# A tower of scan blocks, attention and a slot mixture: the betas of layers 1 to 3 out of other tiles in steps 2 and 3, and GpSimd's first two bias adds in step 0

## The chip, the cores and the metric

One Trainium2 chip, and one of its cores: the kernel is a single program on core 0. The metric is device microseconds of one launch; lower is better. The kernel before ran three times, and one more launch was profiled.

## What is computed

A small language model "tower" over 8 x 256 tokens of width D = 192. Only the first stage matters here, four layers of a selective-scan block:

```python
x = embedding[tokens] + pos_enc
for l in range(4):                              # L = 4
    h  = layernorm(x) * ln_g[l] + ln_b[l]
    u, v = split(h @ Win[l].T + b_in[l])        # 192 + 192 columns
    uc = dwconv_causal(u, convw[l]) + convb[l]  # 4 taps
    delta, Bm, Cm = softplus(uc @ wd.T + bd), uc @ wB.T + bB, uc @ wC.T + bC
    y = sum_over_state(scan(exp(-delta), uc * Bm) * Cm)   # one number a token
    x = x + ((y * sigmoid(v)) @ Wout[l].T + bout[l])
```

A gated linear attention (one block) and a two-level soft mixture of 8 x 4 experts follow. They are not touched, except that some of their tiles lie where the change puts early weights.

The layernorm's `ln_b` is not added to the rows. It goes through the input projection: the product of `Win[l]` with `ln_b[l]` is a column of 384 numbers ("the betas" of layer l), added to the bias `b_in[l]` in the tile `pc` (column `UB`, three pieces of 128). ScalarE uses this sum as the bias of the activations that write `u` and `sig` of that layer.

## The kernel before

The 2,048 tokens lie in the tile `X` as 16 groups of 128. A chunk is 512 tokens (4 groups), so a layer has 4 chunks, and the tower is a loop of `STEPS = 16` steps and two more to drain. Step i starts chunk i (layer i//4, chunk i%4) and ends older ones: it is a pipeline written out by hand, with one queue of instructions for each engine, and semaphores between them. Each engine works strictly in the order of its own code. Of step i:

- TensorE (from line 988): the products `u` of chunk i (`MM[0]` and `MM[1]`, `five` each, from L185), the transposes of chunk i+1 (`pe_tr`, L936), the product for v (`MM[2]`), the sums over the state of chunk i-2 (`sums`, L970), its output projection (`outs`), and then four products of `z` weights for chunk i-1 (`BZ`, `ZA`, `BA`, `CA`). The fifth, `CB`, waits for ScalarE's `dec` of chunk i-1, since it writes the bank that `dec` reads.
- ScalarE: `u` (L544), first tap `uc` (L548), `sig` (L559, L562), `hhi` (`act_hi`, L432), the cast `sghi` (L571), `y` (L580), the cast `uchi` (L585, waits for the convolution), weights rounded for the next layer (`act_w`, L444 and L447), `dec` (L601), and then `act_ln(i+2)`: `xn` (L416), which waits for GpSimd's `nb`.
- VectorE: three taps for each of two halves (L826, six instructions, "the convolution"), `hlo`/`hhi` (L636), the residual of chunk i-2 (L848), the layernorm statistics of chunk i+2 (L624, L629), `inp` (L864), the scan (L873), `hc` (L883). In steps 0 and 1 `place` (L793) adds the positions to a chunk of `X`.
- GpSimd: low halves of `sig` (`low_gate`, L301 and L303) and of `uc` (`low_conv`, L312 and L317), the reciprocal root of the layernorm (`pool_rs`: `ve` L274, `nm` L276, `rs` L277, `nb` L279), and `add_bout` (L324), which adds the output bias to a chunk of `X`.

What the change touches:

- `early_u(l)` says where the input weights of layers 1 to 3 are put early, for the betas alone. Before: layer 1 in `hc[:, 0]`, layer 2 in `hc[:, 1]`, layer 3 in `xn2`. VectorE writes `hc[:, 0]` in step 1, so those betas must be read by then. SyncE sends the three loads at line 212.
- `pe_beta(pe, l, n)` (L943) is two matmuls of one column. Layer 0's betas go to `TP[0]`, those of layers 1 to 3 into `OP[0]`, all nine columns in step 1, between `CA` and `CB`.
- `add_beta` (L229) on VectorE adds them to `pc`: once, in step 1, between the scan and `hc` of chunk 0.
- `outs(0)` waits for this add, since it writes `OP[0]`.
- GpSimd adds the bias to chunks 0 and 1 at the end of its step 1; from step 2 it adds chunk i at the end of step i.

In the code's words, the order of GpSimd's first steps is

```python
if i == 0:
    low_conv(0); pool_rs(2); low_gate(0)
if i == 1:
    pool_rs(3); low_conv(1); low_gate(1); add_bout(0); add_bout(1)
```

Of the kernel before, what the change touches and what calls it, by code (L numbers as in the profile page):

```python
# [11 lines left out]
P = 128  # L12
B, S, D, LAYERS, KC, V = 8, 256, 192, 4, 4, 8000
T = B * S
NT = T // P
H2 = 2
DH = D // H2
DB = D - P
PH = (P, DB)
# [29 lines left out]
def blocks(nc, A, out, keep):  # L49

    with ExitStack() as ctx:
        at = [0]

        def sb(name, shape, dt=F32):
            size = 4
            for n in shape[1:]:
                size *= n
            t = nc.alloc_sbuf_tensor_at(name, shape, dt, offset=at[0])
            at[0] += (size + 31) // 32 * 32
            return t  # L60
# [67 lines left out]
        fg = sb("fg", [P, 2, BPC, 1 + S])  # L128
        second["z"] = at[0]
        eqk = sb("eqk", [P, 2, CH])  # L130
        cum = sb("cum", [P, BPC, 1 + S])
        qk = sb("qk", [P, CH])
        ast = sb("ast", [P, BPC, 3, P])
# [16 lines left out]
        h2lo = sb("h2lo", [P, CH], F32R)  # L150
        assert at[0] <= 229368
        top = at[0]
        for k, n in widths:
            at[0] = second[k]
            whi[k].append(sb(f"whi_{k}1", [P, H2, n], F32R))
            wlo[k].append(sb(f"wlo_{k}1", [P, H2, n], F32R))
            assert at[0] <= {"u": top, "z": second["z"] + 4 * (2 * CH + BPC * (1 + S) + CH + BPC * 3 * P), "o": second["o"] + 4 * H2 * AW}[k]
# [37 lines left out]
        def early_u(l):  # L195

            n = wst["u"].shape[2]
            flat = xn2[:].rearrange("p t d -> p (t d)") if l == 3 else hc[:, l - 1].rearrange("p h s -> p (h s)")
            return flat[:, 0:H2 * n].rearrange("p (h c) -> p h c", h=H2)

        @block.sync
        def _(sp):
# [23 lines left out]
        def add_beta(dv, l0, l1, bank):  # L226

            ub = pc[:, l0:l1, 0, UB:UB + 3]
            return dv.tensor_tensor(ub, bank[:, 0:3 * (l1 - l0)].rearrange("p (l n) -> p l n", n=3), ub, ALU.add)  # L229
# [17 lines left out]
        def _(pl):  # L247
# [78 lines left out]
            for i in range(STEPS):  # L326
                if i == 0:
                    low_conv(0)
                    pool_rs(2)
                    low_gate(0)  # L330
                if i == 9:
                    pl.memset(iavg[:, 0:P], 0.0).then_inc(s["pl_f"], 1)
                    pl.wait_ge(s["pl_f"], 1)
                    pl.affine_select(out=iavg[:, 0:P], in_=iavg[:, 0:P], compare_op=ALU.not_equal, fill=1.0, base=0,
                                     pattern=[[-1, P]], channel_multiplier=1).then_inc(s["pl_f"], 1)
                    pl.wait_ge(s["pl_f"], 2)
                    avg = iavg[:, P:]
                    pl.memset(avg, 1.0 / MN).then_inc(s["pl_f"], 1)
                    pl.wait_ge(s["pl_f"], 3)
                    pl.affine_select(out=avg, in_=avg, compare_op=ALU.is_ge, fill=0.0, base=0,  # L340
                                     pattern=[[-MN, NS // MN]], channel_multiplier=1).then_inc(s["pl_f"], 1)
                    pl.wait_ge(s["pl_f"], 4)
                    pl.affine_select(out=avg, in_=avg, compare_op=ALU.is_ge, fill=0.0, base=MN - 1,
                                     pattern=[[MN, NS // MN]], channel_multiplier=-1).then_inc(s["pl_f"], 1)
                if i == 1:
                    pool_rs(3)
                    pl.wait_ge(s["pl_nb"], 4)
                    low_conv(1)
                    low_gate(1)
                    add_bout(0)  # L350
                    add_bout(1)
                elif i >= 2:
                    low_gate(i)
                    low_conv(i)
                    add_bout(i)
            pl.wait_ge(s["dv_phi"], 2)
            pl.tensor_tensor(rz1[:, 1:2], rz1[:, 0:1], mhalf[:, 0:1], ALU.pow).then_inc(s["pl_f"], 1)
            def clamp(a):

# [164 lines left out]
        def _(ac):  # L524
# [8 lines left out]
            for i in range(STEPS + 2):  # L533
# [74 lines left out]
                    ac.wait_ge(s["ld_aw"], 16)  # L608
                    ac.copy(awhi[:], awst[:]).then_inc(s["ac_aw"], 1)
                if i == STEPS:  # L610
                    ac.wait_ge(s["pe_ph"], 3)
                    for h in range(H2):
                        ac.copy(phihi[:, h, :], OP[0][:, h * NS:(h + 1) * NS]).then_inc(s["ac_phi"], 1)

# [154 lines left out]
        def _(dv):  # L769
# [45 lines left out]
            for i in range(STEPS + 2):  # L815
# [39 lines left out]
                if 1 <= i <= STEPS:  # L855
# [18 lines left out]
                    dv.wait_ge(s["dv_scan"], k + 1)  # L874
                    if k >= 2:
                        dv.wait_ge(s["pe_y"], k - 1)
                    if k == 0:
                        dv.wait_ge(s["pe_ph"], 2)
                        add_beta(dv, 1, LAYERS, OP[0]).then_inc(s["dv_phi"], 1)
                    for h in range(H2):  # L880
                        dv.wait_ge(s["pe_c"], 2 * k + h + 1)
                        r = slice(0, PH[h])
# [56 lines left out]
        def pe_beta(pe, l, n):  # L939
            for h in range(H2):  # L940
                w = early_u(l)[0:PH[h], h, (UA, UV, VA)[n]] if l else wst["u"][0:PH[h], h, (UA, UV, VA)[n]]
                at_ = OP[0][:, 3 * (l - 1) + n:3 * (l - 1) + n + 1] if l else TP[0][:, n:n + 1]
                r = pe.matmul(at_, w, pc[0:PH[h], l, h, B_:B_ + 1],  # L943
                              start=(h == 0), stop=(h == 1))
            return r

        @block.tensor
        def _(pe):
# [25 lines left out]
            def outs(k, tiles):  # L974
                pe.wait_ge(s["dv_sglo"], 2 * (k + 1))
                pe.wait_ge(s["lo_wo"], k // NC + 1)
                if k == 0:
                    pe.wait_ge(s["dv_phi"], 1)
                if k == STEPS - 1:
                    pe.wait_ge(s["dv_phi"], 5)  # L980
                for t in tiles:
                    if k >= 1 and t % 2 == 0:
                        pe.wait_ge(s["dv_x"], TPC * (k - 1) + t + 2)
                    r = five(pe, OP[t // 2][:, (t % 2) * D:(t % 2 + 1) * D], whi["o"][k // NC % 2], wlo["o"][k // NC % 2], slice(0, D),
                             sghi[:, k % 3], sglo[:, k % 3], slice(t * P, (t + 1) * P), rows=True)
                    if t % 2:
                        r.then_inc(s["pe_o"], 1)

            for i in range(STEPS + 2):
# [10 lines left out]
                    five(pe, MM[1][:], *wu, UV, *x).then_inc(s["pe_u"], 1)  # L1000
                if i == STEPS:
                    outs(i - 2, range(TPC))
                if 2 <= i <= STEPS:
                    pe_tr(pe, i + 1)
                if i < STEPS:
# [17 lines left out]
                if 1 <= i <= STEPS:  # L1023
# [16 lines left out]
                    if i < STEPS:  # L1040
                        pe.wait_ge(s["ac_sig"], 2 * i + 2)
                    five(pe, MM[2][:], *z, CA, *x).then_inc(s["pe_c"], 1)
                    if i == 1:
                        pe.wait_ge(s["ld_c"], 16 * LAYERS)
                        for j in range(1, LAYERS):
                            for n in range(3):
                                r = pe_beta(pe, j, n)
                        r.then_inc(s["pe_ph"], 1)
                    pe.wait_ge(s["ac_dec"], 2 * k + 2)
                    five(pe, MM[3][0:DB, :], *z, CB, *x).then_inc(s["pe_c"], 1)  # L1050
                    if i == STEPS:
                        pe.wait_ge(s["dv_x"], TPC * (STEPS - 2) + 2)
                        pe.wait_ge(s["dv_phi"], 3)
                        for h in range(H2):
                            r = pe.transpose(OP[0][:, h * NS:(h + 1) * NS], slots1[:, h * P:(h + 1) * P], ident[:])
                        r.then_inc(s["pe_ph"], 1)
# [900 lines left out]
```

## Time and profile before

| what | value |
|---|---|
| median of 3 runs | 684.01 us (683.05 to 684.18) |
| the profiled execution | 684.82 us, of which 683.1 us are its span |
| TensorE busy | 615.9 us (90% of the span) |
| VectorE busy | 453.3 us (66%) |
| ScalarE busy | 371.1 us (54%) |
| GpSimd busy | 291.6 us (43%) |
| granted TensorE clock, mean | 0.990 |

The span runs from the first to the last instruction of one execution. The busy shares are averages over stages that differ: the tower takes the first part of the span (its first steps, which the change touches, lie below 95 us), and the experts the last. A busy share says little of what holds up a stage; the chain of work that ended last and the idle time before an instruction say it.

### The profile page before, as it was taken

Reading aid. Unit: us, or ns where it says so; the run is one execution under the profiler, and the core shown is the slowest. Engines: PE = TensorE matmul, PEld = TensorE weight load, DVE = VectorE, ACT = ScalarE, POOL = GpSimd, SP = SyncE. Lnnn points to the kernel's source line nnn. Section 1 sums busy time; section 2 is a strip of 40 time slices with the busy share of each in tenths; the row PEclk is TensorE's granted clock in tenths of the full one; section 3 lists DMA queues with packets and bytes.
Section 4 is the critical chain, followed back from the end, with each engine's and each line's share of the span. In section 5 each row is a group of like instructions: output and inputs, shape, how many; then the busy total and the mean of one; then the engine's idle time right before and its main releaser. Section 6 shows DMA issues by size and latency. Waiting matters only on the chain.

```text
span 683.1 us, 11919 instructions
## 1 busy us (share of the span) xinstructions
PE 615.9 (90%) x4270; PEld 537.1 (79%) x4270; DVE 453.3 (66%) x1069; ACT 371.1 (54%) x944; POOL 291.6 (43%) x286
## 2 busy tenths in 40 slices
PE   4898889998999999988878887988999999999997
PEld 4676767777777777777878787657888999999997
DVE  6889999899889988866756555455776333333334
ACT  2765766667677766356647887454665322222220
POOL 7866667677876666746654221121000011111110
PEclk9989999999999999999999999999999999999999
DMA  3900011001100000000002000254200699999973
GB/s 86 279 5 13 0 30 36 12 1 30 36 13 3 4 1 1 0 1 1 1 1 71 0 1 1 71 139 165 91 2 1 204 292 327 301 317 324 332 233 110
DMA packets 24498, 60.41 MB, mean 88 GB/s; under 512 B 5544, under 2 KB 13088, under 8 KB 24440
## 3 DMA queue, kind: packets, MB, share of 16 engines
q1 hardware_dynamic: 20048, 54.88, 24.8%
q0 software_dynamic: 4128, 4.57, 3.1%
q8 instruction: 34, 0.56, 0.3%
q10 hardware_dynamic: 264, 0.20, 0.1%
q14 instruction: 24, 0.20, 0.1%
HBM read 54.88 MB, written 1.57 MB: 83 GB/s over the span
## 4 chain that ended last, share of the span: by engine, by line
PE 41%; DVE 21%; ACT 15%; POOL 12%; issue 8%; DMA 1%; DVEq 0%; POOLq 0%; ACTq 0%
PE mm L1840 8%; PE op L1858 7%; DVE uc L826 5%; PE mm L1846 5%; PE mm L185 5%; ACT xn L416 4%; POOL nb L279 3%; DVE X L848 2%; POOL rs L277 2%; ACT uc L548 2%; ACT u L544 2%; PE op L1826 1%; DVE YN L1589 1%; PE op L185 1%; PE op L1828 1%
## 5 line engine op out<-in xcount | busy, mean ns | idle before, releaser
L1685 DVE SCALAR_TENSOR_TENSOR ac<-mm,b1b,gl 128x128 f32<-128x128 f32 x128 | 36.1, 345 | 90.0 <-ACT gl L1552 90.0
L826 DVE SCALAR_TENSOR_TENSOR uc<-u,pc,uc 128x512 f32<-128x512 f32 (+1 forms) x96 | 81.6, 864 | 21.0 <-ACT uc L548 18.7
L1455 POOL DMA_DIRECT2D oall<-osb x30 | 20.9, 696 | 174.9 <-DVE osb L1677 174.9
L1552 ACT ACTIVATE gl<-mm,b1b 128x128 f32<-128x128 f32 x128 | 36.6, 368 | 97.6 <-PE mm L1846 97.6
L416 ACT ACTIVATE xn<-X,nb,rs 128x192 f32<-128x192 f32 x80 | 37.2, 536 | 74.8 <-POOL nb L279 74.8
L185 PE MATMUL mm<-uchi,whi_z 128*128 128x512 f32 (+1 forms) x160 | 64.4, 403 | 4.3 <-ACT dec L601 4.3
L185 PE MATMUL mm<-uchi,wlo_z 128*128 128x512 f32 (+1 forms) x160 | 63.6, 398 | 0.0
L1840 PE MATMUL mm<-sl2T,w1b 128*128 128x128 f32 x512 | 62.5, 275 | 0.0
L1840 PEld LDWEIGHTS mm<-sl2T,w1b 128*128 128x128 f32 x512 | 61.2, 192 | 0.2
L1858 PE MATMUL op<-w2b,ac 128*128 128x192 f32 x256 | 50.2, 339 | 0.2 <-DVE ac L1685 0.2
L301 POOL TENSOR_TENSOR sglo<-sig,sghi 128x512 fp32r<-128x512 f32 x16 | 22.0, 1373 | 56.1 <-ACT sghi L571 56.0
L1858 PEld LDWEIGHTS op<-w2b,ac 128*128 128x128 f32 x256 | 40.7, 189 | 4.3 <-DVE ac L1685 0.7
L185 PE MATMUL mm<-hhi,whi_u 128*128 128x512 f32 x96 | 40.5, 422 | 3.3 <-DVE hhi L636 2.2
L185 PEld LDWEIGHTS mm<-uchi,whi_z 128*128 128x128 f32 (+1 forms) x160 | 28.5, 178 | 13.1 <-ACT dec L601 5.1
L185 PE MATMUL mm<-hhi,wlo_u 128*128 128x512 f32 x96 | 38.7, 403 | 0.0
L936 PE MATMUL tp<-ident,xn 128*128 128x128 f32 (+1 forms) x160 | 21.7, 279 | 17.5 <-ACT xn L416 17.4
L324 POOL TENSOR_TENSOR X<-X,bout 128x768 f32<-128x768 f32 x16 | 36.7, 2297 | 1.2
L1846 PE MATMUL mm<-sl2T,w1b 64*128 64x128 f32 x512 | 37.2, 285 | 0.0
L873 DVE TENSOR_TENSOR_SCAN hs<-dec,inp 128x1028 f32<-128x1028 f32 x16 | 36.8, 2300 | 0.6
L936 PEld LDWEIGHTS tp<-ident,xn 128*128 128x128 f32 (+1 forms) x160 | 16.6, 126 | 24.8 <-ACT xn L416 24.6
L185 PEld LDWEIGHTS mm<-uchi,wlo_z 128*128 128x128 f32 (+1 forms) x160 | 28.5, 178 | 9.2 <-issue 0.4
L1846 PEld LDWEIGHTS mm<-sl2T,w1b 64*128 64x128 f32 x512 | 31.1, 187 | 3.9
(295 smaller groups left out, 1714.9 us busy)
## 6 DMA issues: line engine op xcount, KB each, us to landing
w1b<-w SPq DMA_DIRECT2D x32, 768.0 KB, 8.5
w2b<-w SPq DMA_DIRECT2D x32, 384.0 KB, 4.7
wsl<-wsl SPq DMA_DIRECT2D x8, 576.0 KB
b2b<-b SPq DMA_DIRECT2D x32, 96.0 KB, 6.8
oall<-osb POOLq DMA_DIRECT2D x30, 96.0 KB, 7.3
wst_z<-wz SPq DMA_DIRECT2D x4, 576.0 KB, 3.9
wst_u<-wu SPq DMA_DIRECT2D x4, 384.0 KB, 3.6
out<-X SPq DMA_DIRECT2D x8, 192.0 KB, 1.9
```

What stands on the lines that cost most here:

```text
L185: r = pe.matmul(dst, x if rows else w, w if rows else x, start=(n == 0), stop=(n == 4))
L301: pl.tensor_tensor(lo, sig[p][:, 0, :], hi[:, 0, :].bitcast(F32), ALU.subtract).then_inc(s["dv_sglo"], 1)
L324: pl.tensor_tensor(xx, xx, bout[:].unsqueeze(1).broadcast_to([P, TPC, D]), ALU.add).then_inc(s["bou"], 1)
L416: ac.activation(xn[:, j % 2, t, :], X[:, TPC * c + t, :], ACT.Identity, bias=nb[:, j % 2, t:t + 1], scale=rs[:, j % 2, t:t + 1]).then_inc( ...
L826: dv.scalar_tensor_tensor(out=o, in0=u[r, p, h, :, k:k + S], scalar=pc[r, l, h, W1 + k - 1:W1 + k], in1=o, op0=ALU.mult, op1=ALU.add).then ...
L873: dv.tensor_tensor_scan(flat(hs), flat(dec), flat(inp), 0.0, ALU.mult, ALU.add).then_inc(s["dv_scan"], 1)
L936: r = pe.transpose(TP[h][0:PH[h], t * P:(t + 1) * P], xn[:, j % 2, t, h * P:h * P + PH[h]], ident[:])
L1552: ac.activation(gl[:, n % 2, c, :], MM[2 * (n % 2) + 1][:, c * P:(c + 1) * P], ACT.Gelu_apprx_tanh, bias=b1b[:, k, HID // P + c:HID // P + ...
L1685: dv.scalar_tensor_tensor(out=ac2[:, n % 2, c, :], in0=MM[2 * (n % 2)][:, c * P:(c + 1) * P], scalar=b1b[:, k, c:c + 1], in1=gl[:, n % 2, ...
L1840: pe.matmul(MM[2 * (n % 2) + half][:, cs], w1b[n][:, half * HID + c * P:half * HID + (c + 1) * P], x[:, 0], start=(c == 0), stop=False)
L1846: r = pe.matmul(MM[2 * (n % 2) + half][:, cs], w1b[n][rows, 2 * HID + c * P:2 * HID + (c + 1) * P], x[rows, 1], start=False, stop=(c == HI ...
L1858: r = pe.matmul(OP[n % 2][:, 0:D], ac2[:, n % 2, c, :], w2b[n][:, c, :], start=(c == 0), stop=(c == 3))
```

## The change

The early weights of layers 1 and 2 move from `hc` to `ast` and to a new tile `wst3`. The betas of layers 1 and 2 are worked out in step 2 and those of layer 3 in step 3, into `TP[0]`; TensorE waits there until VectorE has read `TP[0]` for `hlo`. VectorE adds them in two pieces, ahead of `hc` of chunks 1 and 2, and TensorE waits for each add ahead of the next transposes, which write `TP[0]`. `outs(0)` waits for nothing of it any more. GpSimd adds the bias to chunks 0 and 1 in step 0, after `low_gate(0)`. The other lines count semaphores that have one more event.

```diff
         eqk = sb("eqk", [P, 2, CH])
+        third = at[0]
         cum = sb("cum", [P, BPC, 1 + S])
...
+        at[0] = third
+        wst3 = sb("wst3", [P, 3 * 256])
...
         def early_u(l):
             n = wst["u"].shape[2]
-            flat = xn2[:].rearrange("p t d -> p (t d)") if l == 3 else hc[:, l - 1].rearrange("p h s -> p (h s)")
-            return flat[:, 0:H2 * n].rearrange("p (h c) -> p h c", h=H2)
+            return (None, ast[:].rearrange("p b n s -> p (b n s)"), wst3, xn2[:].rearrange("p t d -> p (t d)"))[l][:, 0:H2 * n].rearrange("p (h c) -> p h c", h=H2)
...
                     pool_rs(2)
                     low_gate(0)
+                    add_bout(0)
+                    add_bout(1)
...
                     low_conv(1)
                     low_gate(1)
-                    add_bout(0)
-                    add_bout(1)
...
-                    if k == 0:
-                        dv.wait_ge(s["pe_ph"], 2)
-                        add_beta(dv, 1, LAYERS, OP[0]).then_inc(s["dv_phi"], 1)
+                    if 1 <= k <= 2:
+                        dv.wait_ge(s["pe_ph"], k + 1)
+                        add_beta(dv, 1 if k == 1 else 3, 3 if k == 1 else LAYERS, TP[0]).then_inc(s["dv_phi"], 1)
...
-                at_ = OP[0][:, 3 * (l - 1) + n:3 * (l - 1) + n + 1] if l else TP[0][:, n:n + 1]
-                r = pe.matmul(at_, w, pc[0:PH[h], l, h, B_:B_ + 1],
+                m = n + (3 if l == 2 else 0)
+                r = pe.matmul(TP[0][:, m:m + 1], w, pc[0:PH[h], l, h, B_:B_ + 1],
...
-                if k == 0:
-                    pe.wait_ge(s["dv_phi"], 1)
...
+                if 3 <= i <= 4:
+                    pe.wait_ge(s["dv_phi"], i - 2)
                 if 2 <= i <= STEPS:
                     pe_tr(pe, i + 1)
...
-                    if i == 1:
+                    if 2 <= i <= 3:
                         pe.wait_ge(s["ld_c"], 16 * LAYERS)
-                        for j in range(1, LAYERS):
+                        pe.wait_ge(s["dv_hlo"], 2 * (i + 2))
+                        for j in (1, 2) if i == 2 else (3,):
                             for n in range(3):
                                 r = pe_beta(pe, j, n)
                         r.then_inc(s["pe_ph"], 1)
```

## Rows read from the trace of the kernel before

**Rows 1.** The chain of work that ended last, 28 to 75 us: start, us, what.

```profile
41.44 6.62 PE op L943 x36
48.05 4.14 PE mm L185 x10
52.30 0.70 ACT u L544
...
63.39 0.68 DVE hlo L636
...
68.97 2.48 PE mm L185 x5
...
74.23 2.48 DVE awlo L901
```

**Rows 2.** Timeline of TensorE: start us, us, line, tiles, [idle before <-releaser].

```profile
41.27 3.70 PE L943 MATMUL op<-pc,hc 128*128 128x1 f32 x24
44.90 3.15 PE L943 MATMUL op<-pc,xn 128*128 128x1 f32 x12
...
53.19 1.03 PE L936 MATMUL tp<-ident,xn 128*128 128x128 f32 x8
...
67.04 0.45 PE L185 MATMUL mm<-uchi,whi_z 128*64 128x512 f32 x1 [2.68 <-ACT dec L601]
...
91.93 1.09 PE L936 MATMUL tp<-ident,xn 128*128 128x128 f32 x8 [1.57 <-ACT xn L416]
```

**Rows 3.** Timeline of ScalarE, steps 1 to 3.

```profile
47.99 1.86 ACT L416 ACTIVATE xn<-X,nb,rs 128x192 f32<-128x192 f32 x4 [3.74 <-POOL nb L279]
49.76 0.49 ACT L444 CAST whi_o<-wst_o 128x384 fp32r<-128x384 f32 x1
...
57.53 1.06 ACT L571 CAST sghi<-sig 128x1024 fp32r<-128x1024 f32 x1
...
74.11 0.68 ACT L544 ACTIVATE u<-mm,pc 128x512 f32<-128x512 f32 x1
```

**Rows 4.** Timeline of VectorE, steps 1, 2 and 4.

```profile
33.62 6.74 DVE L826 SCALAR_TENSOR_TENSOR uc<-u,pc,uc 128x512 f32<-128x512 f32 x6 [0.66 <-ACT uc L548]
...
41.93 0.96 DVE L793 TENSOR_TENSOR X<-X,pos 128x768 f32<-128x768 f32 x1
...
45.67 2.30 DVE L873 TENSOR_TENSOR_SCAN hs<-dec,inp 128x1028 f32<-128x1028 f32 x1
48.16 0.17 DVE L229 TENSOR_TENSOR pc<-op,pc 128x9 f32<-128x9 f32 x1 [0.19 <-PE op L943]
...
51.09 1.57 DVE L236 TENSOR_TENSOR wlo_o<-wst_o,whi_o 128x384 fp32r<-128x384 f32 x1
...
53.88 9.59 DVE L826 SCALAR_TENSOR_TENSOR uc<-u,pc,uc 128x512 f32<-128x512 f32 x6 [1.04 <-ACT uc L548]
...
93.33 4.79 DVE L826 SCALAR_TENSOR_TENSOR uc<-u,pc,uc 128x512 f32<-128x512 f32 x6 [1.24 <-ACT uc L548]
```

**Rows 5.** Timeline of GpSimd, steps 0 to 2; last the group on `X`: ns min/median/max.

```profile
38.23 1.60 POOL L303 TENSOR_TENSOR sghi<-sig,sghi 64x512 fp32r<-64x512 f32 x1
44.50 0.23 POOL L274 TENSOR_SCALAR ve<-mv 128x4 f32<-128x4 f32 x1 [4.67 <-DVE mv L629]
...
45.01 1.04 POOL L277 TENSOR_TENSOR rs<-ve,mhalf 128x4 f32<-128x4 f32 x1
46.13 1.83 POOL L279 TENSOR_TENSOR nb<-nm,rs 128x4 f32<-128x4 f32 x1
48.04 1.29 POOL L312 TENSOR_TENSOR uclo<-uc,uchi 128x512 fp32r<-128x512 f32 x1
...
L324 POOL TENSOR_TENSOR X<-X,bout x3: 1830/2277/2770, 53.9 to 72.6; 128x768 f32<-128x768 f32 x3
```

**Rows 6.** Windows: us, PE, PEld, DVE, ACT, POOL busy (x), granted clock, DMA.

```profile
45.00:48.00 3.00, 3.00 (x13) 2.91 (x13) 2.93 (x2) 0.01 (x1) 2.88 (x3) 0.50 0.00 0
...
51.40:54.00 2.60, 2.60 (x17) 2.18 (x15) 1.53 (x3) 1.66 (x3) 2.44 (x3) 0.95 0.12 29
```

More of the change, by code:

```diff
@@ L355, in _ @@
                     add_bout(i)
-            pl.wait_ge(s["dv_phi"], 2)
+            pl.wait_ge(s["dv_phi"], 3)
             pl.tensor_tensor(rz1[:, 1:2], rz1[:, 0:1], mhalf[:, 0:1], ALU.pow).then_inc(s["pl_f"], 1)
@@ L610, in _ @@
                 if i == STEPS:
-                    ac.wait_ge(s["pe_ph"], 3)
+                    ac.wait_ge(s["pe_ph"], 4)
                     for h in range(H2):
@@ L976, in outs @@
                 pe.wait_ge(s["lo_wo"], k // NC + 1)
-                if k == 0:
-                    pe.wait_ge(s["dv_phi"], 1)
                 if k == STEPS - 1:
-                    pe.wait_ge(s["dv_phi"], 5)
+                    pe.wait_ge(s["dv_phi"], 6)
                 for t in tiles:
@@ L1052, in _ @@
                         pe.wait_ge(s["dv_x"], TPC * (STEPS - 2) + 2)
-                        pe.wait_ge(s["dv_phi"], 3)
+                        pe.wait_ge(s["dv_phi"], 4)
                         for h in range(H2):
```

## The prediction

> **What bounds the kernel now.** I read the chain of work that ended last first, and of it only the stretch that the change touches. In step 1 it runs through TensorE: 36 one-column matmuls (the 18 of the betas of layers 1 to 3, each recorded as two) take 6.62 us, and ten matmuls behind them lead to ScalarE's `u` of chunk 2 at 52.30 [rows 1]. The reader is to see that the betas, which nothing needs before layer 1, stand ahead of work that is needed at once.
>
> Then I read each engine's timeline around it, for what comes next when the betas are gone. ScalarE had ended `whi_o` at 49.76 + 0.49 = 50.25 and then stood still for 2.05 us; before that it waited 3.74 us for GpSimd's `nb` [rows 3]. So `nb` of chunk 3 is the next bound of `u`, and it ends at 47.96, with the scan (45.67 + 2.30 = 47.97) [rows 4, 5].
>
> VectorE's timeline holds the second finding: the six taps of chunk 2 take 9.59 us, those of chunk 4 only 4.79, those of chunk 1 6.74 [rows 4]. During the 9.59 us GpSimd ran `add_bout` twice, from 53.9, 1.83 and 2.28 us [rows 5], and `low_gate(2)` after it. Instructions with two tensors in SBUF on both engines exclude each other: `nb`, four numbers, took 1.83 us and ended with the scan; `wlo_o`, 384 numbers a partition, took 1.57 us [rows 4, 5].
>
> The window view at last gives the clock: 0.50 between 45 and 48 us, while the last betas ran, and 0.95 again from 51.4 [rows 6].
>
> **The change, part by part.** All against the profiled execution: span 683.1 us, 684.82 with what lies around it. That is 0.8 us over the median of the runs, so I take the difference off the median, 684.01.
>
> *Betas out of step 1.* They held TensorE 3.63 us at full clock (41.27 to 44.90, 24 records, 0.15 each) and 3.15 us at half (12 records, 0.26 each) [rows 2, 6]. Without them `CB` waits only for `dec` (until 44.3, just after `CA`), and `u` of chunk 2 for `inp` (before the scan, 45.6). Even at half clock, 0.43 us a matmul (ten in 4.14 us for the mix of [rows 1]), its first half is there by 47.9 and its second by 50. ScalarE then starts `u` behind `whi_o`, at 50.28: 52.30 - 50.28 = **2.0 us earlier**. The gain isn't 6.6 us, as `nb` is not moved: it waits for the scan.
>
> *Adds in step 0.* GpSimd is idle from 39.83 to 44.50 (4.67 us) [rows 5]; two adds want 1.83 + 2.28 = 4.1. The first must wait until the last tap of chunk 1 has ended (40.3), and runs to about 42.1; `place` of chunk 3 (41.93, 0.96 us) [rows 4] asks next and ends as before, by 42.9; the second add then runs to 44.6. So `ve` comes 0.1 to 0.2 us late, `rs` at 45.2 instead of 45.01, still ahead of the scan at 45.67, and `nb` ends with the scan as before. Price: nothing. Cover: the idle 4.67 us, and 0.66 us between `rs` and the scan. If the cover is gone, `rs` (1.04 us) and `nb` follow the scan: 1.3 us. `bout` (sent at 18.7, 10.0 us to its landing) is there.
>
> *The taps of chunk 2.* They start at 51.9 instead of 53.88. GpSimd, no later than before, is now in `low_conv(1)` (from 48.04, 1.29 us a piece [rows 5]) and `low_gate(1)`, until 54. Each GpSimd operation on two such tensors that goes first costs a tap about 1 us: taps of chunk 1 beside the two of `low_gate(0)` took 6.74, 1.95 over the clean 4.79. Here I count two again: the second piece of `low_gate(1)` against the second tap, and the first of `low_gate(2)` (ScalarE's `sghi`, 57.53 + 1.06 before [rows 3], now 56.6) against the last. So 6.7 us instead of 9.59: **2.9 us**. Bounds: 4.79 (no clash) and 9.59 (as many as before).
>
> The rule behind it is in the Trainium skill, "SBUF — State Buffer", section "SBUF: two separate sides": the pair of ports that VectorE and GpSimd share is an exclusive lock, and who begins first keeps it for the whole instruction. `nb` against the scan agrees (1.83 us for four numbers), but `rs` (45.01 to 46.05) did not hold up the scan, which took its usual 2.30. By the rule alone every clash would cost what is left of the other's instruction, at most 1.3 us beside a low half, and two of them at most 2.6 instead of my 1.95: the sum would be 4.2 instead of 4.9.
>
> *Betas in steps 2 and 3.* TensorE in step 2 runs without a stop from `pe_tr(3)` (53.19) to the end of `CA` (64.4), 11.2 us. `xn` of chunk 3 ends at 49.85 as before, so now from 49.9 to 61.1. `hlo` of chunk 3 (63.39 + 1.4 before) is done at 59.9, so the new wait costs nothing. 24 records at 0.15 us end at 64.7. In the kernel before TensorE stood idle here, 2.68 us ahead of `CB`, for `dec` [rows 2]. `CB` then runs to 66.9 if the clock halves again, and the first half of `u` of chunk 3 to 69.0. ScalarE wants it at 74.11 - 4.9 = 69.2 [rows 3]. It fits by 0.2 us; queued behind the betas are `CB`, wanted for `hc` at the scan's end (66.3) plus 0.9, and `u`. Layer 3's 12 records (1.8 us, 3.15 at half clock) lie before the 1.57 us idle ahead of the transposes of step 4 [rows 2] and `dec`'s wait of step 3. Price of both: nothing if the clock behaves, up to 2.7 if the first 24 run at 0.26 us.
>
> *The adds of betas.* One of 0.17 us [rows 4] becomes two. The first frees `hc` of chunk 0 by 0.2 us, off the path; the others stand before `hc`, and behind it VectorE waits for `awhi` in step 2 and for ScalarE's tap in step 4 (1.24 us [rows 4]). Nothing. TensorE's waits for them end with the scan, before `xn`, which waits for the same scan. Nothing.
>
> *Loads.* As many, as large, at the same place of SyncE's queue. Nothing.
>
> **Sum.** 2.0 + 2.9 = 4.9 us by the end of the taps of chunk 2. From there the chain goes through VectorE: `hlo`, statistics, scan, `nb`, `xn`, `awhi`, `awlo` at 74.23 [rows 1], each released by the one ahead. No load and no clock time stands in between, so the whole rest shifts. 684.0 - 4.9 = **679.1 us**.
>
> **Rivals.**
>
> (a) *As forecast*, one clash more or less: 4.0 to 5.9 us gained, 678.1 to 680.0. Chance 0.58.
>
> (b) *No clash, or the late clash falls away*: taps in 4.8 to 5.6 us, 6 to 6.8 gained, 677.2 to 678.0. For it: two starts lie within 0.1 us of each other. Chance 0.08.
>
> (c) *The adds in step 0 take longer than the gap.* For it: an add has taken 2.77 us beside VectorE [rows 5]; two of them from 39.9 end at 45.4, `rs` would start at 46.0, behind the scan's start, and `nb` 1.3 us late: 4.9 - 1.3 = 3.6, 680.4. Against it: only `place` reads two SBUF tensors in that stretch. By the rule of "SBUF — State Buffer" named above, `rs` would then be shut out for the whole scan. Chance 0.12.
>
> (d) *TensorE becomes the bound in step 2.* The 24 records go at the half clock's pitch, 24 x 0.26 = 6.3 instead of 3.6; `u` of chunk 3 is 2.7 - 0.2 = 2.5 us late: 2.4 gained, 681.6. For it: the clock did fall during the betas [rows 6]. Against it: 24 went through before it fell. Chance 0.12.
>
> (e) *The gain is taken back*: another order of clashes in steps 3 and 4 costs 3.5 to 6.3 us. Within 1.4 us of 684.0. Nothing in the rows speaks for it, as the order stays tied to the same events. Chance 0.05.
>
> (f) *Slower: the clock stays at half.* Betas of light load in two steps instead of one, ahead of `CB` and `u`: a `u`, transposes, `MM[2]`, sums, `outs` and five z products are some 14.5 us of TensorE in a step at full clock, so a whole step at half costs 14.5 less about 1.3 of slack, 13 us: 684.0 - 4.9 + 13 = 692. It decides from about 6.5 us of dense work (half-clock time of 13 us) on. Against it: the clock was back 3.4 us after dense work began at 48.0 [rows 1, 6]. Chance 0.05.
>
> **Numbers.** Likeliest: 679.1. Left out of the range: (e), (f) and the outer parts of (b) and (d), so 677.5 to 681.8. A measurement of this kernel can tell about 0.2%, 1.4 us, from no change. Faster by more: (a) to (d), 0.90; within: 0.05; slower: 0.05.
>
> **What would show it.** `u` of chunk 2 at 50.3; two `add_bout` ending near 44.6 and `nb` of chunk 3 still near 48.0; six taps of chunk 2 in 6.7 us from 51.9; the scan of chunk 1 4.9 us earlier than 68.86; 24 beta records from about 61.1 without a stop, in 3.6 us; `u` of chunk 3 on ScalarE at 69.2, with no wait for TensorE; and the same 4.9 us in every later step. Wrong would be: `nb` near 49.3 (c), a wait of ScalarE's `u` for TensorE in step 3 (d), a clock of 0.50 for more than about 10 us in steps 2 to 4 (f), or a shift that shrinks along the tower (e).

## The result and the profile after

The changed kernel took 679.34 us (median of 5 runs, 678.76 to 680.55); the kernel before, on the same chip, 684.18 us (5 runs, 683.05 to 685.8). The ratio is 0.9927, with a 95% interval of 0.9906 to 0.9948: faster by 0.7%, about 5 us. Forecast were 679.1 us in a range of 677.5 to 681.8. The span of the profiled execution went from 683.1 to 677.6 us.

The line numbers of the new file are two to three higher than those of before. ScalarE's timeline of the changed kernel (start us, us, line, tiles, idle before and what ended it), against [rows 3]:

```profile
48.06 1.86 ACT L418 ACTIVATE xn<-X,nb,rs 128x192 f32<-128x192 f32 x4 [3.76 <-POOL nb L281]
49.83 0.49 ACT L446 CAST whi_o<-wst_o 128x384 fp32r<-128x384 f32 x1
50.23 0.68 ACT L546 ACTIVATE u<-mm,pc 128x512 f32<-128x512 f32 x1
...
70.28 0.69 ACT L546 ACTIVATE u<-mm,pc 128x512 f32<-128x512 f32 x1 [1.09 <-PE mm L188]
```

`u` of chunk 2 starts behind `whi_o`, at 50.23 instead of 52.30: the forecast said 50.28. But `u` of chunk 3 waits 1.09 us for TensorE, which the forecast had not.

VectorE's timeline, against [rows 4]:

```profile
41.98 0.98 DVE L795 TENSOR_TENSOR X<-X,pos 128x768 f32<-128x768 f32 x1
...
45.73 2.30 DVE L875 TENSOR_TENSOR_SCAN hs<-dec,inp 128x1028 f32<-128x1028 f32 x1
...
50.36 0.80 DVE L238 TENSOR_TENSOR wlo_o<-wst_o,whi_o 128x384 fp32r<-128x384 f32 x1 [0.89 <-ACT whi_o L446]
...
51.79 6.67 DVE L828 SCALAR_TENSOR_TENSOR uc<-u,pc,uc 128x512 f32<-128x512 f32 x6 [0.45 <-ACT uc L550]
...
63.85 2.30 DVE L875 TENSOR_TENSOR_SCAN hs<-dec,inp 128x1028 f32<-128x1028 f32 x1
...
68.12 0.74 DVE L885 SCALAR_TENSOR_TENSOR hc<-mm,pc,hs 64x512 f32<-64x512 f32 x1 [1.11 <-PE mm L188]
...
70.28 1.48 DVE L903 TENSOR_TENSOR awlo<-awst,awhi 128x1280 fp32r<-128x1280 f32 x1
71.86 4.54 DVE L828 SCALAR_TENSOR_TENSOR uc<-u,pc,uc 128x512 f32<-128x512 f32 x6
```

The six taps of chunk 2 took 6.67 us (forecast 6.7, before 9.59), and the scan of chunk 1 comes at 63.85 instead of 68.86 us: 5.0 us. Here too a half of `hc` waits for TensorE, 1.11 us.

GpSimd's timeline, against [rows 5]:

```profile
39.97 4.67 POOL L326 TENSOR_TENSOR X<-X,bout 128x768 f32<-128x768 f32 x2
44.72 0.23 POOL L276 TENSOR_SCALAR ve<-mv 128x4 f32<-128x4 f32 x1
...
45.22 1.04 POOL L279 TENSOR_TENSOR rs<-ve,mhalf 128x4 f32<-128x4 f32 x1
46.34 1.68 POOL L281 TENSOR_TENSOR nb<-nm,rs 128x4 f32<-128x4 f32 x1
...
52.39 1.60 POOL L305 TENSOR_TENSOR sghi<-sig,sghi 64x512 fp32r<-64x512 f32 x1
56.63 1.29 POOL L303 TENSOR_TENSOR sglo<-sig,sghi 128x512 fp32r<-128x512 f32 x1 [2.64 <-ACT sghi L573]
```

The two adds end at 44.64, `rs` starts at 45.22, ahead of the scan, and `nb` ends with it, at 48.02. That step of the forecast holds to a tenth of a microsecond.

TensorE's timeline, against [rows 2], and its windows (us, busy of PE, PEld, DVE, ACT, POOL, granted clock, DMA), against [rows 6]:

```profile
44.35 0.45 PE L188 MATMUL mm<-uchi,whi_z 128*64 128x512 f32 x1 [2.86 <-ACT dec L603]
...
61.05 1.83 PE L945 MATMUL tp<-pc,ast 128*128 128x1 f32 x12
62.81 2.95 PE L945 MATMUL tp<-pc,wst 128*128 128x1 f32 x12
```

```profile
60.00:64.00 4.00, 4.00 (x24) 3.66 (x22) 3.96 (x15) 1.94 (x4) 2.30 (x4) 0.89 0.00 0
64.00:66.00 2.00, 2.00 (x9) 1.91 (x9) 2.00 (x1) 0.00 (x0) 1.92 (x2) 0.50 0.00 0
66.00:69.00 3.00, 3.00 (x8) 1.93 (x7) 1.85 (x5) 2.82 (x5) 2.84 (x3) 0.50 0.00 0
```

The betas begin at 61.05 (forecast 61.1) without a stop, but the granted clock fell to 0.50, the lower of its two levels (1.2 of 2.4 GHz), during the second twelve records: 24 took 4.64 us instead of 3.6, and `CB` and `u` behind them ran at half clock, as the forecast had them. This is one execution. In a second profiled one of the same kernel (the change again, in experiment 4) the 24 records took the forecast's 3.6 us and `u` of chunk 3 waited for nothing. In both, the chain of waits in this stretch now runs through TensorE (start us, us, what; here of the first), where [rows 1] had mostly VectorE:

```profile
45.85 4.12 PE mm L188 x10
...
61.21 4.54 PE tp L945 x24
65.75 5.57 PE mm L188 x15
```

How a shift travels is seen best in the start of the scan, which each step has once. Scans of chunks 1, 2, 3 and 15 of the profiled executions, us from the span's start, and in brackets the difference to the kernel before:

| kernel | chunk 1 | chunk 2 | chunk 3 | chunk 15 |
|---|---|---|---|---|
| before | 68.86 | 87.68 | 103.50 | 289.25 |
| changed | 63.85 (-5.0) | 82.00 (-5.7) | 98.31 (-5.2) | 284.00 (-5.3) |

From chunk 3 on, the shift goes through the whole tower unchanged.

### The profile page after: what moved, and what is told of

It is laid out like the page before. It is cut to its first block, busy times and chain, and to the rows that moved or that the text cites. A ratio compares the mean times of both kernels' runs of the same rounds, so it can differ in the third digit from the quotient of the medians.

```text
span 677.6 us, 11922 instructions
## 1 busy us (share of the span) xinstructions
PE 614.3 (91%) x4270; PEld 536.6 (79%) x4270; DVE 448.1 (66%) x1070; ACT 370.6 (55%) x944; POOL 291.2 (43%) x286
## 4 chain that ended last, share of the span: by engine, by line
PE 48%; DVE 17%; ACT 15%; POOL 11%; issue 7%; DMA 1%; DVEq 0%; POOLq 0%; ACTq 0%
PE mm L188 9%; PE mm L1843 8%; PE op L1861 7%; PE mm L1849 5%; ACT xn L418 3%; DVE uc L828 3%; POOL nb L281 3%; PE op L188 2%; ACT uc L550 2%; PE mm L972 2%; POOL rs L279 2%; ACT u L546 1%; PE op L1829 1%; DVE X L850 1%; DVE YN L1592 1%
## 5 line engine op out<-in xcount | busy, mean ns | idle before, releaser
L828 DVE SCALAR_TENSOR_TENSOR uc<-u,pc,uc 128x512 f32<-128x512 f32 (+1 forms) x96 | 77.5, 821 | 20.5 <-ACT uc L550 18.1
```

The source lines that it names most:

```text
L828: dv.scalar_tensor_tensor(out=o, in0=u[r, p, h, :, k:k + S], scalar=pc[r, l, h, W1 + k - 1:W1 + k], in1=o, op0=ALU.mult, op1=ALU.add).then ...
```

## The experiments

Every ratio is against the kernel before on the same chip and in the same round; a ratio below 1 is faster. The kernel before took 683.61 us beside betas only, adds only, one column and layer l in step l; 683.9 us beside betas twice, three adds, `y` first and adds ahead of `ve`; and 684.72 us beside the last four of the table. So ratios can be compared between these groups, and medians only within one. The table at the end of this section has the scans of all; each is from one profiled execution.

**1. The betas alone, the adds alone.** The sum of the prediction was 2.0 us for the betas and 2.9 us for the adds. Each part by itself:

```diff
# betas only: the changed kernel with the adds back in step 1
                     low_gate(0)
-                    add_bout(0)
-                    add_bout(1)
...
                     low_gate(1)
+                    add_bout(0)
+                    add_bout(1)
```

> The betas moved to steps 2 and 3 as in the change, the two bias adds left at the end of GpSimd's step 1. Theory A (the two parts add up, as the sum of the prediction has it): ScalarE's u of chunk 2 at 50.3 us, the taps of chunk 2 in 9.6 us as before, 2.0 us gained, 682.2 us. Theory B (what the betas free is lost again in the exclusions between VectorE and GpSimd, since GpSimd's queue of low halves and adds is not moved and the taps, starting 2 us earlier, meet one more of its instructions): u at 50.3 us too, but the taps take about 10.5 us and end near 62.4 us instead of 63.5, 1.1 us gained, 683.1 us.

```diff
# adds only: the kernel before with the adds in step 0
                     low_gate(0)
+                    add_bout(0)
+                    add_bout(1)
...
                     low_gate(1)
-                    add_bout(0)
-                    add_bout(1)
```

> The kernel before with only the two bias adds moved to step 0; the betas stay in step 1. Theory A (the parts add up): u of chunk 2 at 52.3 us as before, taps of chunk 2 in 6.7 us, 2.9 us gained, 681.3 us. Theory B (the taps now start behind low_gate(1) and meet only the first piece of low_gate(2)): taps in about 4.8 to 5.7 us from 53.9 us, so 3.9 to 4.8 us gained, 679.4 to 680.3 us; then the betas' own part is worth 1 us or less beside the adds.

Measured: betas only 683.31 us, ratio 0.9995 (0.9984 to 1.0005), no difference that can be measured; adds only 678.9 us, ratio 0.9922 (0.9901 to 0.9944), all of the gain. Theory B holds in both: with the betas alone the 2.0 us of theory A are excluded, and theory B's 1.1 us, which the scans show (-1.2), lie at the edge of the interval. VectorE's taps of chunk 2 with the betas alone moved, and GpSimd beside them:

```profile
51.68 10.59 DVE L828 SCALAR_TENSOR_TENSOR uc<-u,pc,uc 128x512 f32<-128x512 f32 x6 [0.48 <-ACT uc L550]
```

```profile
50.68 1.49 POOL L303 TENSOR_TENSOR sglo<-sig,sghi 128x512 fp32r<-128x512 f32 x1
52.25 1.60 POOL L305 TENSOR_TENSOR sghi<-sig,sghi 64x512 fp32r<-64x512 f32 x1
53.93 4.42 POOL L326 TENSOR_TENSOR X<-X,bout 128x768 f32<-128x768 f32 x2
```

The taps start 2.2 us earlier and take 1.0 us longer: they now meet GpSimd's `sghi` as well as the adds, and end at 62.27 instead of 63.47. With the adds alone moved the taps start late but stand free (VectorE):

```profile
53.51 4.55 DVE L826 SCALAR_TENSOR_TENSOR uc<-u,pc,uc 128x512 f32<-128x512 f32 x6 [2.11 <-ACT uc L548]
```

They end at 58.06, 0.4 us ahead of the changed kernel's 58.46, though they begin 1.7 us later: the changed kernel's taps lose their head start to `sghi` and `sglo`. The scan of chunk 1 then comes at 64.27, 0.4 us behind the changed kernel's 63.85, because the second half of `inp`, just ahead of the scan, now waits for TensorE (VectorE):

```profile
63.48 0.75 DVE L864 SCALAR_TENSOR_TENSOR inp<-mm,pc,uc 128x512 f32<-128x512 f32 x1 [0.73 <-PE mm L185]
```

That is where the betas in step 1 still cost: TensorE starts late into step 2 and stays late. So the two terms do not add: beside the adds, moving the betas is worth some tenths of a microsecond at the scans (-4.6 against -5.0 to -5.7; -4.9 to -5.0 in the second execution of the change), and nothing that the launches tell.

**2. Do the betas still cost where they stand?** The expectations below speak of the scan of the fourth chunk, which is chunk 3 in the tables.

```diff
# one column of layer 1 in step 2, one of layer 3 in step 3
-                        for j in (1, 2) if i == 2 else (3,):
-                            for n in range(3):
-                                r = pe_beta(pe, j, n)
-                        r.then_inc(s["pe_ph"], 1)
+                        pe_beta(pe, 1 if i == 2 else 3, 0).then_inc(s["pe_ph"], 1)
```

> The changed kernel with most of the beta matmuls left out: one column of layer 1 in step 2 and one of layer 3 in step 3 (4 records each instead of 24 and 12), the others are not computed. Theory A (the betas are hidden where they now stand): the same time as the changed kernel, 679.3 us within 0.5. Theory D (the betas still cost: ScalarE's u of chunk 3 waits 1.1 us for TensorE in the changed kernel): 0.5 to 1.1 us faster, 678.2 to 678.8 us. Theory C (their lateness helps: with u of chunk 3 on time, sglo of chunk 3 again meets the last tap of chunk 3, which then take 5.7 us instead of 4.5): 0.3 to 1.1 us slower than the changed kernel, 679.6 to 680.4 us; the scan of chunk 4 near 98.6 us instead of 98.3.

This kernel leaves out the other beta columns, on TensorE and in VectorE's add, so its output is not that of the model; it only measures what the columns cost.

Measured: 679.99 us, ratio 0.9935 (0.9918 to 0.9952). With 28 of 36 records gone `u` of chunk 3 no longer waits (69.02 us), and the time isn't shorter: nothing speaks for theory D. What C says is seen (the last tap of chunk 3 took 1.80 us, not 0.74), but at the scan of chunk 3 it is worth 0.15 us (98.47 against 98.31), less than the launches can tell. TensorE's lateness and this clash hide each other.

The next kernel works out the betas of layer l in step l, so twelve records in each of steps 1 to 3; its other edits count semaphores and put each layer's sums into the same three columns of `TP[0]`.

```diff
# layer l in step l
-                    if 2 <= i <= 3:
+                    if 1 <= i <= 3:
...
-                        for j in (1, 2) if i == 2 else (3,):
+                        for j in (i,):
```

> The changed kernel with the betas of layer l in step l, for l of 1 to 3: layer 1's twelve records go back to step 1, where TensorE stands idle for 2.86 us ahead of CB, layer 2's stay in step 2. Theory A: step 1 hides twelve records (1.8 us at full clock), u of chunk 2 stays at 50.3 us, and the time is that of the changed kernel, 679.3 us within 0.5. Theory D (the 24 records in step 2 are too many): 0.5 to 1 us faster, with no wait of u of chunk 3 for TensorE. Theory C: that wait goes, but the last tap of chunk 3 meets sglo again, and the time is 0.3 to 0.6 us slower. If step 1 does not hide them, u of chunk 2 starts later than 50.3 us.

Measured: 678.67 us, ratio 0.9927 (0.9911 to 0.9944), the same as the changed kernel. TensorE's rows of step 1, where layer 1's betas fill the idle time ahead of `CB`:

```profile
41.98 1.91 PE L945 MATMUL tp<-pc,ast 128*128 128x1 f32 x12 [0.61 <-DVE hhi L638]
44.24 0.45 PE L188 MATMUL mm<-uchi,whi_z 128*64 128x512 f32 x1 [0.35 <-ACT dec L603]
```

`u` of chunk 2 stays at 50.1 us, so twelve records are free there. The wait of `u` of chunk 3 is gone and the clash back, as with one column. This form is the base of most of what follows.

```diff
# the betas of layers 1 and 2 worked out twice in step 2
-                        for j in (1, 2) if i == 2 else (3,):
+                        for j in (1, 2, 1, 2) if i == 2 else (3,):
```

> The changed kernel with the betas of layers 1 and 2 worked out twice in step 2, 48 records instead of 24, which end 5.5 us later or so (0.15 us each at full, 0.26 at half clock). Theory D (TensorE is by now the bound of step 2, hidden only behind awlo by some tenths of a us): u of chunk 3 waits for TensorE about 1.1 + 5.5 us, and the scan of chunk 2 comes 5 us later than 82.0 us; 684 us. Theory A (the betas are hidden): below 681 us.

Measured: 685.45 us, ratio 1.0020 (1.0004 to 1.0037). ScalarE's `u` of chunk 3:

```profile
76.02 0.69 ACT L546 ACTIVATE u<-mm,pc 128x512 f32<-128x512 f32 x1 [6.91 <-PE mm L188]
```

It waits 5.8 us longer than in the changed kernel's first execution, and the scan of chunk 2 comes 6.4 us later, as `CB` starts behind 24 more records at 71.38 instead of 65.69. So beyond 24 records each one costs in full: the change has used up TensorE's slack in step 2. Rival (d) had the right place and a price of the right kind.

**3. The cover of the adds in step 0.** A third add there makes it too short.

```diff
# the add of chunk 2 in step 0 too, and not in step 2
                     add_bout(0)
                     add_bout(1)
+                    add_bout(2)
...
-                    add_bout(i)
+                    if i != 2:
+                        add_bout(i)
```

> The changed kernel with the bias add of chunk 2 in step 0 too, so that three adds follow low_gate(0) and the idle time of GpSimd is too short. Prediction's rival (c): rs of chunk 3 comes after the scan of chunk 0 has begun, nb at 49.3 us instead of 48.0, u of chunk 2 at 51.6 us instead of 50.2, so the scan of chunk 1 at 65.2 instead of 63.85 us: 1.3 us slower than the changed kernel in that step. In the next step the absent add frees awlo, at most 1.1 us back, unless TensorE's late u of chunk 3 sets the time there. In all 679.3 to 680.6 us. If nothing in that order mattered, 679.3 us and nb at 48.0.

Measured: 680.42 us, ratio 0.9946 (0.9927 to 0.9965). Eight of the nine runs lie between 679.13 and 681.57; the profiled one is the ninth, 686.27, so its rows and scans are those of the slowest execution. GpSimd and VectorE at the place in question:

```profile
39.85 6.46 POOL L326 TENSOR_TENSOR X<-X,bout 128x768 f32<-128x768 f32 x3
46.39 2.10 POOL L276 TENSOR_SCALAR ve<-mv 128x4 f32<-128x4 f32 x1
```

```profile
45.61 2.85 DVE L877 TENSOR_TENSOR_SCAN hs<-dec,inp 128x1028 f32<-128x1028 f32 x1
```

Rival (c) is real, and dearer than I priced it: the third add first holds up the scan itself (2.85 instead of 2.30 us), and then it is already `ve` that is shut out until the scan has ended, so `nb` ends at 50.09 and `u` of chunk 2 starts 2.1 us late, not 1.3. The median is 1.1 us above the change's 679.34, but the intervals of the ratios overlap, so that sign is only likely. The rest of that profile is told below, under the clock.

**4. Are the clashes what is left?** First an order of GpSimd's queue that keeps adds and low halves away from the taps, with two adds put ahead of `ve`:

```diff
# base: layer l in step l
                     add_bout(0)
-                    add_bout(1)
+                    low_gate(1, (0,))        # first piece only
...
-                    low_gate(1)
+                    low_gate(1, (1,))        # second piece
...
             # in low_conv(i), behind its first piece
+                if i in (2, 3):
+                    add_bout(i - 1)
                 if i >= 2:
                     pool_rs(i + 2)
...
-                    add_bout(i)
+                    if i != 2:
+                        add_bout(i)
```

> The kernel with the betas of layer l in step l, and GpSimd's queue put so that no bias add and no low half stands beside taps: step 0 ends with the add of chunk 0 and the first piece of low_gate(1), the second piece follows low_conv(1), and the adds of chunks 1 and 2 stand in steps 2 and 3 between the first piece of low_conv and ve. Theory E (what is left to gain in these steps are the exclusions of GpSimd and VectorE: 1.9 us in the taps of chunk 2, 1.1 in those of chunk 3, 1.1 in awlo): taps of chunk 2 in 4.8 us instead of 6.7, those of chunk 3 in 4.5, the scan of chunk 2 near 79 us instead of 82.6, and 3 to 4 us less than with the betas a layer a step: 675 to 676 us. Theory F (TensorE is the bound of steps 2 and 3 once the taps are shorter): u of chunk 3 on ScalarE waits for TensorE, 0 to 1.5 us less, 677.2 to 678.7 us.

Measured: 682.3 us (12 runs, 679.83 to 685.56), ratio 0.9975 (0.9957 to 0.9992). Neither expectation. The taps of chunk 2 took 4.82 us and the scan of chunk 1 came at 61.81, as theory E said; but GpSimd's queue had no room ahead of `ve` either:

```profile
60.44 1.82 POOL L331 TENSOR_TENSOR X<-X,bout 128x768 f32<-128x768 f32 x1
62.34 2.10 POOL L276 TENSOR_SCALAR ve<-mv 128x4 f32<-128x4 f32 x1
```

`ve` is shut out behind the scan, again in step 3, and TensorE idled 3.05 us ahead of its transposes of step 4. Then its clock fell (windows of this kernel):

```profile
77.00:86.90 9.90, 8.02 (x39) 6.19 (x37) 8.93 (x19) 2.98 (x5) 9.42 (x9) 1.00 0.01 2
86.90:100.00 13.10, 11.93 (x50) 11.11 (x50) 6.42 (x10) 8.64 (x15) 6.13 (x5) 0.51 0.13 38
```

13 us at half clock with TensorE busy for 11.9 of them, and the scan of chunk 3 at 104.87 instead of 96.6 in the kernel below, which differs in the place of the adds. Some 3 of these 8 us stand already at ScalarE's `u` of chunk 4 (87.87 against 84.83), behind the late `nb`; the other 5 come in the stretch at half clock. This is rival (f)'s mechanism. The profiled execution is the slowest of the twelve, so it need not stand for the others.

Then the adds a step later instead, so that nothing stands ahead of `ve`:

```diff
# base: the order above
             # in low_conv(i)
-                if i in (2, 3):
-                    add_bout(i - 1)
...
-                    if i != 2:
-                        add_bout(i)
+                    add_bout(i - 1)
+            add_bout(STEPS - 1)
```

> The betas of layer l in step l; GpSimd adds the bias of chunk i at the end of step i+1 instead of step i (chunk 0 alone in step 0), and the first piece of low_gate(1) fills the rest of step 0. Nothing stands between low_conv's first piece and ve, where the adds of the order before shut ve out behind the scan. Theory E (exclusions): taps of chunk 2 in 4.8 us instead of 6.7, ve not shut out, the scan of chunk 1 near 61.8 us (7.0 earlier than in the first kernel) and every later one 6.9 to 8 earlier, 676 to 677 us. Theory F (TensorE and its clock): the steps are now short enough that TensorE is the bound, or it idles longer ahead of its transposes and its clock falls to half in dense work, as in the order before: 678 us or more, with a clock of 0.50 in steps 3 or 4.

Measured: 678.27 us, ratio 0.9905 (0.9889 to 0.9920). Taps of chunk 2 in 4.85 us, scan of chunk 1 at 61.92, every later one 6.9 us earlier than in the kernel before, and a granted clock of 1.00 from 50 to 100 us: theory E in its mechanism, and not F. The forecast of 676 to 677 us was 1 to 2 us too low, and this chip's kernel before 0.5 us above that of the first result.

Whether the last tap really loses to who is first: one kernel moved `sglo` by a copy,

```diff
# base: layer l in step l; ScalarE, step 3 alone
+                if i == 3:
+                    ac.copy(y[:], MM[3][:, 0:SUMW * TPC:SUMW])   # and its waits; not again below
                 if 0 < i < STEPS:
...
                     ac.copy(sghi[:, i % 3], sig[p][:]).then_inc(s["ac_sghi"], 1)
```

> The kernel with the betas of layer l in step l, and in step 3 alone ScalarE's copy y ahead of its cast sghi, which puts GpSimd's sglo of chunk 3 0.2 us later. In that kernel sglo began at 75.34 us and the last tap of chunk 3 at 75.37, and the tap took 1.81 us. Theory E (who begins first keeps the other out for its whole instruction, so 0.2 us decide over 1.1): the tap takes 0.74 us, sglo 1.8 us, and the scan of chunk 3 comes 1.1 us earlier than 98.47: 677.6 us. Rival (the tap is slowed whenever the two overlap, whoever is first): no change, 678.7 us.

679.17 us, ratio 0.9933 (0.9908 to 0.9957). Inconclusive: `sglo` moved by 0.1 us only and still won (first GpSimd, then VectorE).

```profile
75.46 1.29 POOL L303 TENSOR_TENSOR sglo<-sig,sghi 128x512 fp32r<-128x512 f32 x1 [5.09 <-ACT sghi L577]
```

```profile
75.43 1.87 DVE L832 SCALAR_TENSOR_TENSOR uc<-u,pc,uc 64x512 f32<-64x512 f32 x1
```

The tap is listed 0.03 us ahead and yet is the one that waits, so two starts that lie this close in the trace do not tell who goes first. The next kernels put the order beyond doubt, by a wait:

```diff
# after taps: base layer l in step l; both: base the adds a step later
                 elif i >= 2:
+                    if i <= 3:
+                        pl.wait_ge(s["dv_conv"], 6 * (i + 1))
                     low_gate(i)
```

> The betas of layer l in step l; GpSimd waits in steps 2 and 3 until the taps of that chunk are done before low_gate. It was sglo against the last tap that cost 0.95 us in the taps of chunk 2 and 1.1 in those of chunk 3 of that kernel; copying y first moved sglo by too little to tell. Theory E: the last taps take 0.74 us, the scan of chunk 1 comes 1 us earlier and that of chunk 3 2 us earlier than with the betas alone a layer a step (98.47 us, so 96.4), 676.7 us. Rival (the low halves that are now late hold up uclo, ve and nb by as much): no change, 678.7 us.

> Both of the above: adds a step later and low_gate of steps 2 and 3 behind the taps. Theory E: as with the adds a step later, and no sglo against the last tap of chunk 3: 0 to 1.1 us less than that kernel, 675 to 677 us. Theory F: TensorE sets the pace, the same time as that kernel.

> The changed kernel itself once more, as a measure for the three others on this chip: 679.3 us within 1 us.

Measured: after taps 677.98 us, ratio 0.9906 (0.9891 to 0.9921); both 676.26 us, ratio 0.9883 (0.9868 to 0.9899); the change again 680.2 us, ratio 0.9936 (0.9922 to 0.9950). VectorE's and GpSimd's rows of the kernel with both:

```profile
51.61 4.85 DVE L834 SCALAR_TENSOR_TENSOR uc<-u,pc,uc 128x512 f32<-128x512 f32 x6 [0.46 <-ACT uc L556]
...
61.84 2.30 DVE L881 TENSOR_TENSOR_SCAN hs<-dec,inp 128x1028 f32<-128x1028 f32 x1
...
69.68 4.53 DVE L834 SCALAR_TENSOR_TENSOR uc<-u,pc,uc 128x512 f32<-128x512 f32 x6
```

```profile
56.59 1.30 POOL L304 TENSOR_TENSOR sglo<-sig,sghi 128x512 fp32r<-128x512 f32 x1 [4.47 <-DVE uc L834]
...
60.72 0.23 POOL L276 TENSOR_SCALAR ve<-mv 128x4 f32<-128x4 f32 x1
...
74.29 1.30 POOL L304 TENSOR_TENSOR sglo<-sig,sghi 128x512 fp32r<-128x512 f32 x1 [5.89 <-DVE uc L834]
```

A wait added to GpSimd brings the scans forward: it starts `sglo` up to 1.2 us later and takes 0.9 us off the taps of chunk 2 and 1.1 off those of chunk 3 of its base (scans of chunks 1 and 2 -5.9 and -7.0 against -5.1 and -5.1). By the launches this gain is only likely, on either base: 0.9906 against 0.9927, and 0.9883 against 0.9905, with intervals that overlap. With both, no tap of chunks 2 and 3 meets a GpSimd instruction except the first of chunk 2, and the scans come 7.0, 8.1 and 8.0 us early. This version is 8.5 us below the kernel before and 3.9 below the change on the same chip, and there the intervals do not touch.

The change again is also a second profiled execution of the changed kernel, and step 2 went otherwise in it. TensorE's second twelve records and ScalarE's `u` of chunk 3, then the windows:

```profile
62.83 1.94 PE L945 MATMUL tp<-pc,wst 128*128 128x1 f32 x12
69.14 0.68 ACT L546 ACTIVATE u<-mm,pc 128x512 f32<-128x512 f32 x1
```

```profile
64.00:66.00 2.00, 2.00 (x10) 1.40 (x10) 2.00 (x1) 0.00 (x0) 1.92 (x2) 0.73 0.00 0
66.00:69.00 3.00, 3.00 (x10) 2.29 (x9) 2.74 (x6) 2.78 (x5) 2.84 (x3) 0.61 0.00 0
```

The clock fell only behind the records, `u` of chunk 3 started at 69.14 with no wait (forecast 69.2), and the last tap of chunk 3 met `sglo` (1.79 us, six taps in 5.57). The scan of chunk 3 came at 98.61, against 98.31 in the first execution, in which TensorE was late.

| kernel | median us | ratio | scan chunk 1 | chunk 2 | chunk 3 |
|---|---|---|---|---|---|
| betas only | 683.31 | 0.9995 | 67.66 (-1.2) | 85.97 (-1.7) | 102.27 (-1.2) |
| adds only | 678.9 | 0.9922 | 64.27 (-4.6) | 83.09 (-4.6) | 98.91 (-4.6) |
| one column | 679.99 | 0.9935 | 63.77 (-5.1) | 82.59 (-5.1) | 98.47 (-5.0) |
| layer l in step l | 678.67 | 0.9927 | 63.75 (-5.1) | 82.57 (-5.1) | 98.46 (-5.0) |
| betas twice | 685.45 | 1.0020 | 63.78 (-5.1) | 88.37 (+0.7) | 104.67 (+1.2) |
| three adds | 680.42 | 0.9946 | 67.67 (-1.2) | 88.82 (+1.1) | 105.12 (+1.6) |
| `y` first | 679.17 | 0.9933 | 63.80 (-5.1) | 82.69 (-5.0) | 98.57 (-4.9) |
| adds ahead of `ve` | 682.3 | 0.9975 | 61.81 (-7.1) | 80.96 (-6.7) | 104.87 (+1.4) |
| adds a step later | 678.27 | 0.9905 | 61.92 (-6.9) | 80.74 (-6.9) | 96.63 (-6.9) |
| `low_gate` after taps | 677.98 | 0.9906 | 62.95 (-5.9) | 80.70 (-7.0) | 96.59 (-6.9) |
| both | 676.26 | 0.9883 | 61.84 (-7.0) | 79.60 (-8.1) | 95.50 (-8.0) |
| the change again | 680.2 | 0.9936 | 63.89 (-5.0) | 82.72 (-5.0) | 98.61 (-4.9) |

## Why the prediction was right, and where it was not

*`u` of chunk 2 and `nb` of chunk 3.* Right: 50.23 and 48.02 (forecast 50.3 and 48.0). That `nb` and not TensorE would be the next bound kept the betas' 6.6 us from being counted in full.

*Adds in step 0 at no price.* Right: they ended at 44.64 (44.6), `rs` at 45.22 (45.2). The cover is as thin as said; one add more cost 2.1 us at `u`, where rival (c) had 1.3, since the scan is held up 0.5 us and `ve`, not only `rs`, is shut out behind it.

*The taps of chunk 2 in 6.7 us.* Right: 6.67, with the two clashes counted, `sghi` against the second tap and `sglo` against the last. Both were shown by kernels that take them away: 4.85 us without either.

*The sum, 2.0 + 2.9.* The total was right (5.0 at the scan of chunk 1), its split as a statement about the parts was not. In the change itself both terms came as forecast: the taps of chunk 2 start 2.1 us earlier and take 2.9 us less. The terms were read along one timeline, each after the other; alone, the betas are worth 1.2 us at the scans and the adds 4.6. What the betas free, the taps lose again in `low_gate`; what the adds free is there whether the taps start at 52 or at 53.5. The order of the terms decides which of them seems to earn the gain.

*TensorE in step 2: "it fits by 0.2 us".* Missed in one of two profiled executions. In the first, the term mis-sized is the 24 records: 3.6 us forecast, 4.64 measured, so `u` of chunk 3 was 1.09 us late (`CB` and `u` at half clock were in the forecast). In the second they took 3.6 us and `u` started at 69.14, as forecast. What differs is when the clock fell, and no run shows what decides that. By the forecast's own reckoning in rival (d) the late `u` should have cost some 1 us; that it did not was luck. It cost nothing because VectorE was at `wlo_u` and `awlo` until 71.8, and `awlo` itself took 1.48 instead of 2.48 us [rows 1], as the add of chunk 2 was over by then; the late `u` also took `sglo` past the last tap of chunk 3 (4.54 us for six taps). That gave 0.7 us more in step 3, and a wait of 0.4 us for TensorE in step 4 took most of it back. Without the late TensorE the shift at the scan of chunk 3 is the same to 0.15 us (one column) or 0.3 us (the change again).

*"The whole rest shifts."* Right: -5.2 at the scan of chunk 3, -5.3 at that of chunk 15.

*The rival on the other side, (f).* It did not happen in the change, but the reason I gave against it, the clock's return by 51.4 us in the kernel before [rows 6], does not carry over to other stretches: two orders of the same work (adds ahead of `ve`, three adds) had 13 and 8 us at half clock in dense work, in the slowest execution of each. Seen so, a chance of 0.05 was low.

*The rule of the ports.* The Trainium skill, "SBUF — State Buffer", section "SBUF: two separate sides", says that VectorE, where it has two inputs in SBUF, and GpSimd exclude each other for whole instructions on the pair of ports that they share. The runs agree for `ve` (four numbers, 2.10 us behind the scan, against 0.23) and for adds, low halves and taps; two clashes cost 1.9 us (6.67 against 4.79), so the 1.95 of the forecast was nearer than the 2.6 from the rule's upper bound. For `rs` the measurement differs from the rule: at 45.22 to 46.26 it lies across the start of the scan at 45.73, and the scan took its 2.30 us, as in every kernel here where the two lie so.

## What to carry to other kernels

Where two engines exclude each other, price an instruction by what stands beside it on the other engine, not by its own time, and look for the stretch where the other engine does not read two SBUF tensors: moving two adds of some 2 us each brought the scans 4.6 us forward, and a wait that delays a low half by a microsecond brought them 0.8 to 1.9 us forward. When a change has two parts, a sum along the timeline forecasts the total, not what each is worth; run each alone. And before a gain frees an engine to start earlier, read what it will meet there. Profile a step that fits by some tenths of a microsecond more than once: here it fitted in one execution and not in the other.

## What the runs showed of the hardware

The granted clock of TensorE falls at different moments in two executions of the same kernel, and how long it stays down varies. In the first execution of the change it fell to 0.50 during the second twelve one-column records and stayed there for some 6 us (64 to 70). In the second it fell behind them, at about 65 us, and was back by 68.5. With the adds ahead of `ve` it stood at 0.51 from 86.9 to 100 us; TensorE had been idle for 3.05 us, from 85 to 88. With three adds it stood at 0.50 from 54 to 62 us, after TensorE had been idle for 3.73 us (48.3 to 52.0), and at 0.53 from 70 to 77 (windows of that kernel):

```profile
54.00:62.00 8.00, 8.00 (x36) 7.58 (x35) 7.79 (x9) 6.05 (x10) 5.09 (x5) 0.50 0.10 28
62.00:70.00 8.00, 8.00 (x40) 6.95 (x39) 6.39 (x15) 4.94 (x9) 3.97 (x6) 0.90 0.00 0
70.00:77.00 7.00, 7.00 (x22) 5.43 (x23) 3.78 (x7) 0.28 (x2) 0.00 (x0) 0.53 0.00 0
```

In the kernel with both it was at 1.00 from 50 to 95 us. What decides when it falls and how long it stays is not shown. The wide spread of the adds ahead of `ve` (679.83 to 685.56 us) and the one outlier of the three adds would fit this, but only one execution of each was profiled, so that stays open.
